# Sliding-window attention: neighbouring ring slots in one score matmul, six split and six turned buffers, a quarter of the high-half casts on VectorE, one y buffer

### What does this kernel compute?

```python
x = x + _L0_attn_ref(_layernorm(x), Wq, Wk, Wv, Wo)
...
q = einsum('bld,dhk->blhk', x, Wq) / sqrt(dh);  k, v likewise
g = einsum('bgd over 16-token groups');  side_k, side_v = g @ Wk, g @ Wv      # 128 side keys
qb = q.reshape(B, nb, 128, H, dh)                       # blocks of 128 tokens
k_cat = [k of block n-1, n, n+1, side_k];  v_cat likewise
logits = einsum('bnqhd,bnkhd->bnhqk', qb, k_cat)        # 128 x 512 for one head of one block
logits += 0 where |key - query| <= 127 and inside the sequence, else -1e9  (side keys: 0)
m = max(logits, 0);  probs = exp(logits - m) / (sum(exp(logits - m)) + exp(-m))
y = einsum('bnhqk,bnkhd->bnqhd', probs, v_cat);  out = einsum('blhk,hkd->bld', y, Wo)
```

### Which lines change?

The four tiles of a head's scores (block before, own, after, side) are placed in one of three orders, so that tiles whose ring slots are neighbours lie side by side and one matmul covers them. The mask has eight tiles, and a slice of it gives each order. The split buffers go from eight to six and the turned buffers from four to six, and the values product lags three steps, not two. In every group of four heads, the last one's high part is cast by VectorE instead of ScalarE. Blocks at the ends of a sequence, with three tiles instead of four, have 768 columns turned instead of 1024. One `y` buffer takes the place of two.

```diff
-    SCORE_AHEAD, EXP_AHEAD, SPLIT_AHEAD, TURN_AHEAD, PV_LAG = 4, 3, 2, 1, 2
+    SCORE_AHEAD, EXP_AHEAD, SPLIT_AHEAD, TURN_AHEAD, PV_LAG = 4, 3, 2, 1, 3
     NBUF = 4
-    NPARTS = 8
+    NPARTS = 6
+    CAST_BY_DVE = 3
...
+    SIDE_LAST, RIGHT_FIRST, OWN_FIRST = ORDERS = ((LEFT, OWN, RIGHT, SIDE_TILE), (RIGHT, LEFT, OWN, SIDE_TILE),
+                                                  (OWN, RIGHT, LEFT, SIDE_TILE))
...
-        pt = [sb(f"probsT{n}", [P, 2 * 4, P], F16) for n in range(NBUF)]
+        pt = [sb(f"probsT{n}", [P, 2 * 4, P], F16) for n in range(NPARTS)]
-        y = [sb(f"y{n}", [P, HD // 2], F32) for n in range(2)]
+        y = sb("y", [P, HD // 2], F32)
...
-            tiles = [(LEFT, (j - 1) % RING), (SIDE_TILE, SIDE), (OWN, j % RING), (RIGHT, (j + 1) % RING)]
-            return [(t, slot) for t, slot in tiles if (t, place) not in ((LEFT, FIRST), (RIGHT, LAST))]
+            slots = {LEFT: (j - 1) % RING, SIDE_TILE: SIDE, OWN: j % RING, RIGHT: (j + 1) % RING}
+            tiles = [(t, slots[key]) for t, key in enumerate(order_of(at, v))]
+            return tiles if place == INNER else tiles[1:]
...
-                pv_done.wait(sp, at.heads + v - NBUF)
-                sp.dma_start_transpose(pt[v % NBUF][:], parts_of[v % NPARTS][:].rearrange("p s n -> p (s n)")
-                                       ).then_inc(turned[v % NPARTS], 16)
+                pv_done.wait(sp, at.heads + v - NPARTS)
+                sp.dma_start_transpose(pt[ring(at, v)][:, turned_tiles(at, v)], flat(at, v)).then_inc(turned[ring(at, v)], 16)
...
             def split_high(at, v):                      # ScalarE
+                if v % 4 == CAST_BY_DVE:
+                    return
...
+            def split_high(at, v):                      # VectorE, called ahead of largest(at, u + SCORE_AHEAD)
+                if v % 4 != CAST_BY_DVE:
+                    return
+                cols = columns(place_of(at, v))
+                exp_done.wait(dve, at.heads + v)
+                dve.wait_ge(turned[ring(at, v)], turn_count(at, v - NPARTS))
+                nc.vector.tensor_copy(parts_of[ring(at, v)][:, HI, cols], probs[v % NBUF][:, cols]
+                                      ).then_inc(phi_done[v % 4], 1)
...
-                        normalise_y(at, u - 4, at.before(j))
+                        normalise_y(at, u - 4, at.before(j) if h == 3 else at.item(j, YT1) + 1)
```

More of the change, by code:

```diff
@@ L57, in __init__ @@
         self.g = sb("side_sums_T", [P, KD, 2, (BATCH + 1) * P], F16)
-        self.mask = sb("mask", [P, 4 * P], BF16)
+        self.mask = sb("mask", [P, 8 * P], BF16)
         self.ident32 = sb("ident32", [P, P], F32)
@@ L146, in _ @@
                                     channel_multiplier=-1).then_inc(consts_ready, 1)
-            for tile, sign in ((LEFT, -1), (RIGHT, 1)):
+            for tile, sign in ((0, -1), (2, 1), (4, 1), (5, -1)):
                 outer = w.mask[:, tile * P:(tile + 1) * P]
@@ L213, in _ @@
         def _(pe):
-            pe.wait_ge(consts_ready, 5)
+            pe.wait_ge(consts_ready, 7)
             for n in range(8):
@@ L720, in attention_phase @@
     LAST_ORDER = [V1, Q0, XTR, Q1, K0, YT1, K1, SK0, OUTP, YT0, V0, SV0]
+    SIDE_LAST, RIGHT_FIRST, OWN_FIRST = ORDERS = ((LEFT, OWN, RIGHT, SIDE_TILE), (RIGHT, LEFT, OWN, SIDE_TILE),
+                                                  (OWN, RIGHT, LEFT, SIDE_TILE))
+    MASK_OF = {SIDE_LAST: 0, RIGHT_FIRST: 4, OWN_FIRST: 3}
     PIECES = [[(V1, 0)], [(V1, 1)], [(Q0, 0)], [(Q0, 1)], [(XTR, 0), (Q1, 0)], [(Q1, 1)], [(K0, 0)], [(K0, 1), (YT1, 0)],
@@ L796, in attention_phase @@
         exp_done = Events("exp_done")
-        phi_done = Events("phi_done")
+        phi_done = [sem(f"phi_done{n}") for n in range(4)]
         plo_done = Events("plo_done", NBUF)
-        pv_done = Events("pv_done", NBUF + 1)
+        pv_done = Events("pv_done", NPARTS + 1)
         turned = [sem(f"turned_back{n}") for n in range(NPARTS)]
@@ L820, in __init__ @@
                 self.heads = self.round * U
-                self.eights = self.round * (U // NPARTS)
+                self.quarters = self.round * (U // 4)
                 self.halves = self.round * (2 * RING)
@@ L868, in __init__ @@
                 self.heads, self.halves, self.blocks = NBLK * H, NBLK * 2, NBLK
-                self.eights = NBLK * H // NPARTS
                 self.items = PRE_ITEMS + 4 * BATCH + NI * NBLK
@@ L922, in place_of, with order_of, low_columns, mask_of @@
             return INNER
-        def columns(place):
-            return slice(P if place == FIRST else 0, 3 * P if place == LAST else 4 * P)
+        def order_of(at, v):
+            place = place_of(at, v)
+            if place == INNER and (v // H) % RING == 0:
+                return OWN_FIRST
+            return RIGHT_FIRST if (v // H) % RING == RING - 1 and place != FIRST else SIDE_LAST
+        def columns(place):
+            return slice(0 if place == INNER else P, 4 * P)
+        def low_columns(place):
+            return slice(0, 4 * P if place == INNER else 3 * P)
+        def mask_of(at, v):
+            cols = columns(place_of(at, v))
+            first = MASK_OF[order_of(at, v)] * P
+            return w.mask[:, first + cols.start:first + cols.stop]
         def tiles_of(at, v):
             j, place = v // H, place_of(at, v)
-            tiles = [(LEFT, (j - 1) % RING), (SIDE_TILE, SIDE), (OWN, j % RING), (RIGHT, (j + 1) % RING)]
-            return [(t, slot) for t, slot in tiles if (t, place) not in ((LEFT, FIRST), (RIGHT, LAST))]
+            slots = {LEFT: (j - 1) % RING, SIDE_TILE: SIDE, OWN: j % RING, RIGHT: (j + 1) % RING}
+            tiles = [(t, slots[key]) for t, key in enumerate(order_of(at, v))]
+            return tiles if place == INNER else tiles[1:]
+        def flat(at, v):
+            split = parts_of[ring(at, v)][:].rearrange("p s n -> p (s n)")
+            return split if place_of(at, v) == INNER else split[:, P:7 * P]
+        def turned_tiles(at, v):
+            return slice(0, 8) if place_of(at, v) == INNER else slice(1, 7)
         def turn_count(at, v):
-            return (at.eights + v // NPARTS + 2) * 16
+            return ((at.heads + v) // NPARTS + 2) * 16
+        def ring(at, v):
+            return (at.heads + v) % NPARTS
         def half(v):
@@ L955, in _ @@
             for n in range(NPARTS):
-                sp.dma_start_transpose(pt[n % NBUF][:], parts_of[n][:].rearrange("p s n -> p (s n)")).then_inc(turned[n], 16)
+                sp.dma_start_transpose(pt[n][:], parts_of[n][:].rearrange("p s n -> p (s n)")).then_inc(turned[n], 16)
                 sp.wait_ge(turned[n], 16)
@@ L961, in _ @@
             end = End()
-            for n in range(NPARTS):
-                sp.wait_ge(turned[n], turn_count(end, n if n < TURN_AHEAD else n - NPARTS))
+            for v in range(TURN_AHEAD - NPARTS, TURN_AHEAD):
+                sp.wait_ge(turned[ring(end, v)], turn_count(end, v))
         @block.gpsimd
@@ L976, in split_low @@
                 cols = columns(place_of(at, v))
-                phi_done.wait(pool, at.heads + v)
-                nc.gpsimd.tensor_tensor(parts_of[v % NPARTS][:, LO, cols], probs[v % NBUF][:, cols],
-                                        parts_of[v % NPARTS][:, HI, cols], ALU.subtract).then_inc(plo_done.sem, 1)
+                pool.wait_ge(phi_done[v % 4], at.quarters + v // 4 + 1)
+                nc.gpsimd.tensor_tensor(parts_of[ring(at, v)][:, LO, low_columns(place_of(at, v))], probs[v % NBUF][:, cols],
+                                        parts_of[ring(at, v)][:, HI, cols], ALU.subtract).then_inc(plo_done.sem, 1)
             def body(at, b):
@@ L1043, in turn_y @@
                 for r in range(4):
-                    last = nc.tensor.transpose(bank[:, r * P:(r + 1) * P], y[h][:, r * P:(r + 1) * P], w.ident32[:])
+                    last = nc.tensor.transpose(bank[:, r * P:(r + 1) * P], y[:, r * P:(r + 1) * P], w.ident32[:])
                 last.then_inc(item_done, 1)
@@ L1095, in values @@
                     pe.wait_ge(lo_done, at.item(j, YT1) + 1)
-                pe.wait_ge(turned[v % NPARTS], turn_count(at, v))
+                pe.wait_ge(turned[ring(at, v)], turn_count(at, v))
                 out = y_ps[half(v)][:, (h % 8) * DH:(h % 8 + 1) * DH]
+                low = 4 if place_of(at, v) == INNER else 3
                 passes = [(t, slot, a, b) for t, slot in tiles_of(at, v) for a, b in ((HI, HI), (HI, LO), (LO, HI))]
                 for n, (t, slot, a, b) in enumerate(passes):
-                    last = nc.tensor.matmul(out, pt[v % NBUF][:, 4 * a + t, :],
+                    last = nc.tensor.matmul(out, pt[ring(at, v)][:, low * a + t, :],
                                             vr[:, slot, b, h * DH:(h + 1) * DH],
@@ L1168, in _ @@
             pe.wait_ge(lo_done, PRE_ITEMS)
-            pe.sem_inc(pv_done.sem, NBUF + 1 - PV_LAG)
+            pe.sem_inc(pv_done.sem, NPARTS + 1 - PV_LAG)
             pe.sem_inc(scores_done.sem, 1)
```

(22 more changed lines are left out.)

### Where does the old version spend its time?

One profiled execution on the slowest core, in us unless ns is written; L12 is line 12 of the kernel. 1 busy time (PEld: TensorE's weight loads), 2 busy tenths in 40 slices (PEclk: granted clock), 3 DMA queues, 4 the chain that ended last, 5 costly groups with the idle time before them and its releaser, 6 DMA issues. The chain is left out here.

```text
span 2381.9 us, 86866 instructions
## 1 busy us (share of the span) xinstructions
PE 2133.8 (90%) x34394; PEld 1692.7 (71%) x34394; DVE 1889.1 (79%) x4448; ACT 2158.8 (91%) x4422; POOL 1641.8 (69%) x1453
## 2 busy tenths in 40 slices
PE   1888885799999999999999999999999999979998
PEld 0555553578878777887877878787788788746666
DVE  6789996588888877887877888887787888768885
ACT  2988884599999999999999999999999999879997
POOL 0677775477777757777776777776677777656765
PEclk9999997899999999999999999999999999989999
DMA  5100000599999999999999999999999999901011
GB/s 187 60 0 0 0 0 1 93 168 171 166 170 167 169 164 162 170 172 163 170 170 164 168 174 169 171 168 169 164 169 169 171 168 170 162 10 36 26 35 36
DMA packets 1111260, 299.04 MB, mean 126 GB/s; under 512 B 1091440, under 2 KB 1109872, under 8 KB 1110896
## 3 DMA queue, kind: packets, MB, share of 16 engines
q1 hardware_dynamic: 1110896, 294.00, 80.0%
HBM read 14.68 MB, written 8.39 MB: 10 GB/s over the span
## 5 line engine op out<-in xcount | busy, mean ns | idle before, releaser
L978 POOL TENSOR_TENSOR probs_split<-probs,probs_split 128x512 f16<-128x512 f32 (+1 forms) x1026 | 1160.0, 1133 | 451.8 <-ACT probs_split L1254 451.8
L1300 DVE CUSTOM_DVE_ANT_0 probs<-score_ps,mask,neg_qk_scale 128x512 f32<-128x512 f32 (+1 forms) x1028 | 740.0, 720 | 140.7 <-PE score_ps L1082 138.3
L1241 ACT ACTIVATE probs<-probs,minus_max 128x512 f32<-128x512 f32 (+1 forms) x1027 | 715.6, 697 | 23.8 <-DVE minus_max L1300 22.9
L1254 ACT ACTIVATE probs_split<-probs 128x512 f16<-128x512 f32 (+1 forms) x1026 | 627.7, 612 | 14.2
L1100 PEld LDWEIGHTS y_ps<-v_parts,probsT 128*128 128x128 f16 x11922 | 456.4, 98 | 175.1 <-DMA probsT<-probs_split 108.6
L1100 PE MATMUL y_ps<-v_parts,probsT 128*128 128x64 f16 x11922 | 517.2, 193 | 66.6 <-DMA probsT<-probs_split 63.2
L1079 PE MATMUL score_ps<-k_parts,q_parts 64*128 64x128 f16 (+1 forms) x4524 | 380.0, 234 | 7.8 <-DVE minus_max L1300 5.4
L1082 PE MATMUL score_ps<-k_parts,q_parts 64*128 64x128 f16 (+1 forms) x4524 | 380.0, 234 | 0.0
L1079 PEld LDWEIGHTS score_ps<-k_parts,q_parts 64*128 64x128 f16 x4524 | 290.7, 94 | 50.0 <-DVE minus_max L1300 20.2
L1082 PEld LDWEIGHTS score_ps<-k_parts,q_parts 64*128 64x128 f16 x4524 | 290.7, 94 | 0.0
L1011 PE MATMUL item_ps<-b_xT,wk_split 128*128 128x128 f16 x3168 | 224.2, 222 | 18.1 <-DVE b_xT L1292 10.2
(11 more groups left out here) (173 smaller groups left out, 4024.5 us busy)
## 6 DMA issues: line engine op xcount, KB each, us to landing
probsT<-probs_split SPq DMA_TRANSPOSE x1033, 4.1
out_x<-x_resident SPq DMA_DIRECT2D x16, 512.0 KB, 3.0
x_resident<-in_L_attn_x SPq DMA_DIRECT2D x14, 512.0 KB, 4.3
raw_up<-in_L_ffn_w_up SPq DMA_DIRECT2D x1, 1024.0 KB, 5.9
raw_down<-in_L_ffn_w_down SPq DMA_DIRECT2D x1, 1024.0 KB, 7.8
raw_q<-in_L_attn_Wq SPq DMA_DIRECT2D x1, 1024.0 KB, 9.7
raw_k<-in_L_attn_Wk SPq DMA_DIRECT2D x1, 1024.0 KB, 11.7
raw_v<-in_L_attn_Wv SPq DMA_DIRECT2D x1, 1024.0 KB, 13.5
```

Of the source, the lines that this page charges most:

```text
L978: nc.gpsimd.tensor_tensor(parts_of[v % NPARTS][:, LO, cols], probs[v % NBUF][:, cols], parts_of[v % NPARTS][:, HI, cols], ALU.subtract).th ...
L1241: nc.scalar.activation(probs[v % NBUF][:, cols], probs[v % NBUF][:, cols], ACT.Exp, bias=bias[:, j % 2, h:h + 1], scale=-1.0, accum_out=su ...
L1254: nc.scalar.activation(parts_of[v % NPARTS][:, HI, cols], probs[v % NBUF][:, cols], ACT.Copy).then_inc(phi_done.sem, 1)
L1300: nc.vector.tensor_tensor_reduce(out=probs[v % NBUF][:, cols], in0=score_ps[v % NBUF][:, cols], in1=w.mask[:, cols], scale=w.neg_qk_scale[ ...
```

### What were the times without the change?

| what | value |
|---|---|
| median of 3 runs | 2376.45 us (2375.83 to 2380.56) |
| the profiled execution, time | 2383.6 us |
| its span | 2381.9 us |
| TensorE busy | 2133.8 us, 90% of the span |
| ScalarE busy | 2158.8 us, 91% |
| VectorE busy | 1889.1 us, 79% |
| GpSimd busy | 1641.8 us, 69% |
| casts to the high part of `probs` on ScalarE | 1026, 627.7 us busy |
| DMA transposes of the split probabilities | 1033, median 4.1 us from issue to landing |

### Faster or slower?

Faster: a run takes 1.7% less time than it did.

The kernel after takes 2339.84 us (median of 4, 2334.24 to 2342.11) beside 2378.51 us (median of 4) for the kernel before on the same chip: a ratio of 0.9833, 95% interval 0.9815 to 0.985. That is 39 us less. The profiled execution of after took 2342.05 us, with a span of 2340.3 us.

What follows compares the result with a forecast made beforehand. ScalarE was taken to set the pace; after the change three engines would end between 1.39 and 1.54 us a head. Waits keep it near 1.53, 0.055 us less over 1024 heads: 56 us off 2376.45, predicted 2318 us, range 2268 to 2368.

Steps and rivals of the forecast that it cites:

- the wait as a part of the gain: TensorE's wait for the transposes: the longer lag and two further turned buffers should take away most of it.
- the setup stays: Outside the steady stretch of heads: setup and feed-forwards were said to keep their time.
- ScalarE sets the pace, and a quarter of its casts removed frees it: ScalarE, busy 584 of 600 us (1.58 us a head), loses 58 us of casts, leaving 526 us, 1.39 a head.
- TensorE stands only for late transposes: TensorE, busy 573 of 600 us, was said to wait only for late turned probabilities, 39 us of weight loads.
- TensorE becomes the limit, at most 1.50 us a head: TensorE in the steady heads: at most 573 less 5 us, or 1.50 us a head, making it the limit.
- the 1.53 forecast: Time per head after the change: in-order waits between three engines would keep it near 1.53 us, 0.055 us less.
- a third limit: DMA transposes as a third guard: floor estimated at 1.4 us each, steady-state share already 1.13.
- The merged score matmuls give about 5 us in 600: TensorE's score matmuls: columns are paid for, not instructions, so merging them gives about 5 us in 600.
- A VectorE cast costs about 1.0 us: Each cast moved to VectorE: estimated 1.0 us from a 1.09 us SBUF operation, adding 0.25 us a head.
- VectorE's own term: VectorE's busy time per head with the moved casts: from 1.29 us to 1.54 us.
- slower, at about 2435 us, as VectorE becomes the limit: Rival: VectorE casts take 1.4 us or more and some waits stay, 1.64 us a head; slower by over 0.2%: chance 0.10.

### Why was the prediction right in direction, and too large?

**The main cause of the gain is that TensorE no longer waits for the turned probabilities, because the values product runs three steps behind instead of two.** Between 600 and 1900 us of the trace, TensorE's matmuls waited for these transposes for 47.2 us before and 9.1 us after. With the lag put back to two and all else as changed, the wait was 33.9 us and the kernel took 2361.6 us, 18 us more by the ratios (0.991 beside 0.9833, and the intervals are apart). With only lag, buffers, narrower end turns and one y buffer kept, and ScalarE doing all its casts, the wait was 10.8 us and the kernel took 2350.9 us beside 2383.9 before: 31 of the 40 us, of which some 22 lie after the start of the first head. The merged score matmuls come second, with 7 to 14 us. Some 9 us of the gain lie ahead of the first head (it starts at 451.5 and 454.6 us in the two kernels with eight split buffers, at 442.6 to 445.7 in those with six), where six split buffers instead of eight are cleared and turned once each, one after the other (18.5 instead of 24.9 us for the turns). The prediction had the wait as a part of the gain, and not the start-up, of which it said that the setup stays.

**"ScalarE sets the pace, and a quarter of its casts removed frees it" is the step that failed.** ScalarE did get lighter, from 584 to 556.5 us busy in 600 for more heads. But with that edit alone the kernel went from 2383.1 to 2390.3 us, and taking it back from the changed kernel gave 2344.7 us, a ratio to before of 0.9839 beside 0.9833. With the score tiles in their old order the kernel was even no slower with all casts on ScalarE (ratio 0.987) than with a quarter moved (0.9891, overlapping intervals). What looked like a full ScalarE was full for 1261.6 us of 1300; its floor with all casts is the pace of the kernel that has them all and a lighter TensorE, 1300 us for 837 heads or 1.553 us a head at 98.6% busy. The kernel before ran at 1300/819 = 1.587 us. So there was room of 0.034 us a head, 35 us over 1024 heads, which could be had without taking any work from ScalarE, and the lag took most of it. The moved casts lower ScalarE's own need, but VectorE does them in its fixed order ahead of the next maximum, and ScalarE's exponentials then wait for that maximum: 17.0 us of 1300 before, 80.6 with the moved casts alone, 66.4 in the kernel after, 4.6 with the casts put back. The prediction's reading that TensorE stands only for late transposes, for 39 us of weight loads, was also too large: the matmuls stood for 27 of 600 us in all, and for 19.9 of them because of the transposes:

```profile
PE y_ps L1100 <- DMA probsT<-probs_split: 19.9, 39, 1.8
```

**"TensorE becomes the limit, at most 1.50 us a head" held for the engine and not for the kernel.** TensorE's busy time is 575.9 us for 387 heads, 1.49 us each. The head takes 1.553 us (1300/837), not the 1.53 forecast. The 24 us of 600 in which TensorE stands are now mostly waits for VectorE: 12.3 us for the turned x and 5.6 for a free score bank, and 4.1 for transposes. The transposes, named as a third limit, did not become one: with a third of the values product left out a head passed every 1.53 us (1300/849), and the share of the DMA engines was 1.08. Leaving out a third of the values product brought only 26 us, as it ran into VectorE too.

**"The merged score matmuls give about 5 us in 600" was close.** That is some 14 us over the attention, and the tiles in the old order cost 14 us by the ratios (2355.1 us). The size came out by luck, for other reasons than the one given: the columns are the same in both orders. Four heads of a block with four tiles take 1.43 us from their first score matmul to the next work before, and 1.40 us after, with 36 and 12 matmuls, in rows of the start and duration. Before:

```profile
1199.89 0.23 PE L1079 MATMUL score_ps<-k_parts,q_parts 64*128 64x128 f16 x1
...
1201.32 0.84 PE L1011 MATMUL item_ps<-b_xT,wq_split 128*128 128x128 f16 x12
```

After:

```profile
1205.25 0.39 PE L1111 MATMUL score_ps<-k_parts,q_parts 64*128 64x512 f16 x1
...
1206.65 0.84 PE L1043 MATMUL item_ps<-b_xT,wk_split 128*128 128x128 f16 x12
```

Even and odd heads run side by side, so 24 fewer matmuls are 12 fewer steps, and 30 ns are 2.5 ns for each, at a granted clock of 1.00. The medians over all such stretches from 900 to 1500 us are 1.431 us (51 of them) and 1.402 us (28), or 2.4 ns. The Trainium skill (TensorE: Matmul & The Clock Gate, section "Wait — 56ns, not 53.3ns?") states about 2.5 ns of fixed cost for a matmul at full clock; the trace agrees. Two heads of an inner block lose 3.75 steps on average (9 to 5.25), 9.4 ns, which makes 4.8 us over 512 pairs. The other 9 us are not the matmuls' own time, and show in part as waits: in the old order TensorE waited 19.5 us of 1300 for transposes instead of 9.1, and ScalarE's casts 19.3 instead of 9.6 for a free split buffer. With all casts on ScalarE the merging was worth some 7 us (2350.9 to 2344.7 us; ratios 0.987 and 0.9839, whose intervals overlap).

**"A VectorE cast costs about 1.0 us" was mis-sized: it took 0.42 us.** The 1.09 us of the nearest operation, with half the columns, was no measure for it. Against that, a small operation got dearer: the sum of the denominators (128x8) takes 669 ns instead of 418, twice a block. Before and after, from 900 to 1500 us:

```profile
L1339 DVE TENSOR_TENSOR denominator<-prob_sums,extra_logit 128x8 f32<-128x8 f32 x48 | 20.1, 418 | 0.0
```

```profile
L1385 DVE TENSOR_TENSOR denominator<-prob_sums,extra_logit 128x8 f32<-128x8 f32 x48 | 32.1, 669 | 0.0
```

VectorE's busy time per head rose from 1.29 to 1.38 us (535.7/387), where 1.54 was forecast. Had the cast been sized right, TensorE's 1.50 us would have been the largest term, and the sum would have promised some 85 us: what it lacked was not a busy time but the mutual waits, 0.065 us a head above the busiest engine (1.553 beside 1.488). So it is in part luck that the measured time lies in the stated range: a cast priced too high stood in for waits that were not counted. Two slips in the sum are small: 56 us off 2376.45 are 2320 us and not 2318, and the head was put at 1.53 us although VectorE's own term was 1.54.

**The rival "slower, at about 2435 us, as VectorE becomes the limit" did not come true**, but its mechanism is real in part: the moved casts alone made the kernel 0.4% slower through waits for VectorE, at a cast of 0.42 us.

What stays open: which of lag and six turned buffers would do without the other. With the lag at two, six turned buffers removed the waits of the issuing queue for a turned buffer (42.4 us of 1300 before, none then); the kernel was 21 us faster than the kernel before, about as much as the start-up and the merged tiles account for, so the buffers by themselves gave little, which no run measures alone. A lag of three with four turned buffers was not tried; by the program the transpose of head u + 1 would then wait for the values product of head u - 3, which is done in that very step. Nor was the effect of the narrower end turns and of the one y buffer taken by itself. And no run shows an order of VectorE's work in which the moved casts would pay.

### What carries over to other kernels?

An engine that is busy for 97% of a stretch, with hardly an idle row of its own, can still be held back by another: look at what the next-busiest engine waits for, since a longer lag between producer and consumer cost only buffers here and gave more than taking a quarter of the casts off the fullest engine. Moving work to an engine that executes in order delays all that stands behind it; price the move by who waits for the instruction after it, and not by the engine's spare share. Undo each part of a compound change and also try it alone: here one of three parts would have looked like the cause by the busy shares, and was worth nothing that could be measured.

### What did the runs show of the hardware?

A tiny VectorE addition took four times as long (0.68 instead of 0.16 us) when a GpSimd instruction was under way. In the kernel after, GpSimd's pair of subtractions starts at 1208.48 us, and the 128x8 denominators that start at 1208.99 take 0.68 us and end when the first subtraction does (1208.48 + 2.28/2 = 1209.62):

```profile
1208.48 2.28 POOL L1010 TENSOR_TENSOR probs_split<-probs,probs_split 128x512 f16<-128x512 f32 x2 [1.86 <-DVE probs_split L1347]
...
1208.99 0.68 DVE L1385 TENSOR_TENSOR denominator<-prob_sums,extra_logit 128x8 f32<-128x8 f32 x1
```

In the kernel before they happened to come at the end of a subtraction (1208.67 + 1.16 = 1209.83), and took 0.23 us:

```profile
1208.67 1.16 POOL L978 TENSOR_TENSOR probs_split<-probs,probs_split 128x512 f16<-128x512 f32 x1 [1.03 <-ACT probs_split L1254]
...
1209.62 0.23 DVE L1339 TENSOR_TENSOR denominator<-prob_sums,extra_logit 128x8 f32<-128x8 f32 x1
```

And where no subtraction was under way, also in the kernel before:

```profile
1222.56 0.16 DVE L1339 TENSOR_TENSOR denominator<-prob_sums,extra_logit 128x8 f32<-128x8 f32 x1
```

The first two end with the GpSimd instruction. In the whole trace of the kernel before, 119 of the 129 start during a subtraction and end a median of 22 ns after it; the other ten take 0.15 to 0.16 us. The Trainium skill (SBUF — State Buffer, section "Who interferes with whom") states that a VectorE instruction with two inputs in SBUF contends with a GpSimd instruction that reads SBUF, and that the one which comes second blocks; the denominators have two SBUF inputs, and both traces agree. The cast suffered little from it (419 ns on the mean), as GpSimd mostly waits for that very cast (112.2 us in 97 waits of the 600 us stretch): of the 256 casts only eight start with 0.2 us or more of a subtraction still to come, and these take 0.44 to 0.58 us.

The median time from issue to landing of a transpose (600 to 1900 us) followed the number of TensorE's instructions: 4.0 to 4.2 us in the four kernels with the old tile order and all passes (before, before with moved casts, and the changed kernel with the old order, with and without moved casts), 3.9 to 4.0 us in the three with merged scores (the changed kernel, the same with the casts put back, and with a lag of two), 3.6 and 3.5 us in the two with a third of the values product left out as well. The instruction queue's packets in the same stretch were 190 to 194, 168 to 170, and 146 and 145. The runs don't tell whether it is the instruction fetch, TensorE's reads or the times at which transposes come that makes the difference.
